# Stores held back behind scatters, eight x tiles ahead, and a reordered entry into the expert slots

## What was changed

Tables and counts: the count of five batches moves on TensorE ahead of the score transposes of the last batch, and its table on VectorE from the last batch's second period to its first. Weights: the copies of W1 and W3 into the buffers of slots 0 and 1 move from ScalarE and VectorE to GpSimd, in the last batch. ScalarE: the first half of the last exponential moves behind the copy of slot 0's transposed x, and an activation of Silu on a small tile follows the second half. VectorE divides the last batch's output ahead of slot 0's gating product. Loads: the first 20 slots' x tiles go through eight buffers instead of four. Outputs: the first 20 slots have a buffer each, and GpSimd issues one indirect DMA a slot at first (scatters on slots 0, 2, 4, 6 and 9, 11, 13, 15, stores between), each behind a wait for that slot's output copy, then two stores a slot at even slots from 10 to 16. To make room, the final read-back and sum use the memory of two attention buffers.

```diff
--- before.py
+++ after.py
@@ -28,6 +28,7 @@
 N_MID = ((B - 1) * TOPK * S - E * (P - 1)) // P - N_EARLY
 N_FIRST = N_EARLY + N_MID
 N_LATE = N_SLOTS - N_FIRST
+AHEAD = 8
 PARTS = B
 PART = NT // PARTS
 POOL_PARTS = (0, 1, 2, 3, 4)
@@ -117,7 +118,8 @@
         qm = [sb(f"qm{i}", [P, 4, S]) for i in range(2)]
         km = [sb(f"km{i}", [P, 4, WIN]) for i in range(2)]
         k_sb = [sb(f"k_sb{i}", [P, WIN]) for i in range(2)]
-        v_lane = [sb(f"v_lane{i}", [P, 4 * H, LANE]) for i in range(2)]
+        v_lanes = sb("v_lanes", [P, 2, 4 * H, LANE])
+        v_lane = [v_lanes[:, i, :, :] for i in range(2)]
         nd = sb("nd", [P, 4, 4, 32])
         negt = sb("negt", [P, 512], BF16)
         pt = sb("pt", [P, 4, 512])
@@ -165,6 +167,7 @@
         table = sb("table", [1, 2 * N_SLOTS + E + 1], I32)
 
         xt_in = [sb(f"xt_in{i}", [P, PAY]) for i in range(4)]
+        xt_first = [sb(f"xt_first{i}", [P, PAY]) for i in range(AHEAD)]
         ix_u = [sb(f"ix_u{i}", [P, 1], U32) for i in range(4)]
         ix_first = [sb(f"ix_first{i}", [P, 1], U32) for i in range(N_FIRST)]
         x_t = [sb(f"x_t{i}", [P, P]) for i in range(2)]
@@ -172,9 +175,11 @@
         act1_t = [sb(f"act1_t{i}", [P, HIDP]) for i in range(2)]
         gated_t = [sb(f"gated_t{i}", [P, HIDP]) for i in range(2)]
         y_sb = [sb(f"y_sb{i}", [P, D]) for i in range(4)]
-
-        fin_y = sb("fin_y", [P, NT, TOPK, D])
-        fin_b = sb("fin_b", [P, NT, D])
+        y_first = [sb(f"y_first{i}", [P, D]) for i in range(N_FIRST)]
+
+        fin_y = v_lanes[:, :, :, :].rearrange("p i h e -> p (i h e)")[:, 0:NT * TOPK * D].rearrange(
+            "p (t k d) -> p t k d", t=NT, k=TOPK)
+        fin_b = pt[:, :, :].rearrange("p j k -> p (j k)").rearrange("p (t d) -> p t d", d=D)
         spread = sb("spread", [P, NT, TOPK, P])
         ex = sb("ex", [P, NT])
         exd = sb("exd", [P, NT])
@@ -312,6 +317,7 @@
         padded = [sem(f"padded{i}") for i in range(2)]
 
         xt_loaded = [sem(f"xt_loaded{i}") for i in range(4)]
+        xt_first_loaded = [sem(f"xt_first_loaded{i}") for i in range(AHEAD)]
         xt_done = sem("xt_done")
         xt_copied = sem("xt_copied")
         ix_ready = sem("ix_ready")
@@ -319,6 +325,7 @@
         h3_done = sem("h3_done")
         act1_ready = sem("act1_ready")
         gated_ready = sem("gated_ready")
+        w0_copied = sem("w0_copied")
         w1_copied = sem("w1_copied")
         w3_copied = sem("w3_copied")
         ye_done = sem("ye_done")
@@ -390,13 +397,25 @@
 
         def slot_weights(eng, r, s):
 
-            if isinstance(s, int) and s in (0, N_EARLY, N_FIRST):
-                eng.wait_ge(table_ready, 1 + (0, N_EARLY, N_FIRST).index(s))
+            if isinstance(s, int) and s in (0, 2):
+                eng.wait_ge(table_ready, 1)
+            if isinstance(s, int) and s in (N_EARLY, N_FIRST):
+                eng.wait_ge(table_ready, 2 + (N_EARLY, N_FIRST).index(s))
             eng.reg_load(r, table[0:1, bass.ds(s + N_SLOTS, 1)])
 
+        def x_rows(s, q):
+
+            if isinstance(s, int) and s < N_FIRST:
+                return xt_first[s % AHEAD], xt_first_loaded[s % AHEAD], s // AHEAD * 16 + 16
+            return xt_in[q], xt_loaded[q], (s - q - N_FIRST) * 4 + 16
+
         def ranks_of(s, q):
 
             return ix_first[s] if isinstance(s, int) and s < N_FIRST else ix_u[q]
+
+        def y_rows(s, q):
+
+            return y_first[s] if isinstance(s, int) and s < N_FIRST else y_sb[q]
 
         def after(s, n):
 
@@ -434,11 +453,13 @@
 
             def load(s, r):
 
-                if after(s, 4):
-                    sp.wait_ge(xt_done, s - 3)
-                    sp.wait_ge(ix_ready, s - 3)
+                ring = AHEAD if isinstance(s, int) else 4
+                if after(s, ring):
+                    sp.wait_ge(xt_done, s - (ring - 1))
+                    sp.wait_ge(ix_ready, s - (ring - 1))
                 row = sp.value_load(table[0:1, bass.ds(s, 1)], min_val=0, max_val=N_ROWS - P)
-                sp.dma_start(xt_in[r][:, :], routed[bass.ds(row, P), :]).then_inc(xt_loaded[r], 16)
+                to, loaded, _ = x_rows(s, r)
+                sp.dma_start(to[:, :], routed[bass.ds(row, P), :]).then_inc(loaded, 16)
 
 
             sp.wait_ge(table_ready, 1)
@@ -666,11 +687,12 @@
                     if b == 0:
                         scores_t(0)
                     project_v()
+                if b == B - 1:
+                    pe.wait_ge(negt_ready, 2 * b + 1)
+                    pe.wait_ge(rows_ready, COUNTED)
+                    count(M1)
                 if 1 <= b < B:
                     scores_t(2 * b)
-                if b == B - 1:
-                    pe.wait_ge(rows_ready, COUNTED)
-                    count(M1)
                 if b + 1 < B:
                     pe.wait_ge(k_copied, b + 2)
                 if b >= 2:
@@ -758,8 +780,11 @@
 
                     pe.wait_ge(xt_copied, s + 2)
                     q = (r + 1) % 4
-                    pe.wait_ge(w1_copied, s + 2)
-                    pe.wait_ge(w3_copied, s + 2)
+                    if after(s, 1):
+                        pe.wait_ge(w1_copied, s)
+                        pe.wait_ge(w3_copied, s)
+                    else:
+                        pe.wait_ge(w0_copied, s + 2)
                     for k in range(KT):
                         last = mm(H1_BANK[n][:, k * P:(k + 1) * P], w13[q][:, k * P:(k + 1) * P], x_t[n][:, :],
                                   start=True, stop=True, skip_group_check=True)
@@ -772,10 +797,11 @@
                 if "x" in stages:
                     q = (r + 2) % 4
                     slot_weights(pe, w_at[q], s + 2)
-                    pe.wait_ge(xt_loaded[q], (s + 2 - q) * 4 + 16)
+                    rows, loaded, n_loaded = x_rows(s + 2, q)
+                    pe.wait_ge(loaded, n_loaded)
 
                     aside("before x")
-                    pe.transpose(XT_BANK[:, 0:P], xt_in[q][:, 0:D], ident).then_inc(xt_done, 1)
+                    pe.transpose(XT_BANK[:, 0:P], rows[:, 0:D], ident).then_inc(xt_done, 1)
                 if "y" in stages:
                     n = r % 2
                     pe.wait_ge(gated_ready, s + 1)
@@ -931,7 +957,8 @@
                 copy_output(2 * b)
                 if b >= 2:
                     copy_pay(b - 2)
-                exp_to(2 * b + 1, 0)
+                if b + 1 < B:
+                    exp_to(2 * b + 1, 0)
                 if b + 1 < B:
                     copy_neg_max(2 * b + 2)
                 if b + 1 < B:
@@ -976,7 +1003,7 @@
             act.wait_ge(ld_e, 16 * len(WE_PIECES))
 
             def step(s, r, stages, aside):
-                if "x" in stages:
+                if "x" in stages and after(s, 0):
                     copy_w1(s + 2, (r + 2) % 4)
                 if "h" in stages and after(s, 0):
                     silu_h1(s, r)
@@ -988,9 +1015,9 @@
                     act.copy(x_t[r % 2][:, :], XT_BANK[:, 0:P]).then_inc(xt_copied, 1)
                 if "y" in stages:
                     act.wait_ge(ye_done, s + 1)
-                    if after(s, 4):
+                    if after(s, N_FIRST + 4):
                         act.wait_ge(y_out[r], (s - r) * 4)
-                    act.copy(y_sb[r][:, :], Y_BANK[r % 2][:, 0:D]).then_inc(ye_copied, 1)
+                    act.copy(y_rows(s, r)[:, :], Y_BANK[r % 2][:, 0:D]).then_inc(ye_copied, 1)
 
                 aside("end")
 
@@ -1002,7 +1029,9 @@
                         copy_h2t(B - 1, LAST)
                 if at == "end":
                     if i == 0:
+                        exp_to(G - 1, 0)
                         exp_to(G - 1, 1)
+                        act.activation(warm[:, :], ct_sb[:, 0:1], ACT.Silu)
                     if i == 1:
                         period0(B)
                         silu_h1(-1, 3)
@@ -1262,6 +1291,10 @@
                     neg_max(2 * b + 1)
                 if b == B - 1:
                     read_counts(M1, 1)
+                    table_tiles(1, P - 1)
+                    table_sums(1)
+                    table_passed(N_EARLY)
+                    table_rows(N_EARLY, 0)
                 if b >= 1:
                     divide_output(b - 1)
                 if b >= 2:
@@ -1279,11 +1312,6 @@
                 if b == 0:
                     norm(2, 3)
                     norm_stats(8, 4)
-                if b == B - 1:
-                    table_tiles(1, P - 1)
-                    table_sums(1)
-                    table_passed(N_EARLY)
-                    table_rows(N_EARLY, 0)
                 if b >= 1:
                     add_residual(b - 1, M0)
                 if b >= 2:
@@ -1313,8 +1341,10 @@
                 dve.tensor_tensor(w_lo[:, :], ex[:, :], w_hi[:, :], ALU.mult).then_inc(w_ready, 1)
 
             def aside(i, at):
+                if i == 1 and at == "a":
+                    divide_output(B - 1)
                 if i == 1 and at == "c":
-                    period0(B)
```

(47 more changed lines are left out.)

## What the kernel has to compute

```python
x = L0_attn_x                                   # (8, 256, 128) float32
sa, ca, ga, sb, cb, gb = modulation of silu(c) @ wmod, one row a batch
h = layernorm(x) * (1 + ca) + sa
x = x + ga * windowed_attention(h)              # 16 heads of 8, chunks of 64, each sees its own and the one before
h = layernorm(x) * (1 + cb) + sb
scores = h @ Wg.T                               # 8 experts
top_vals, top_idx = top_k(scores, 2)
weights = softmax(top_vals)
h1, h3 = h @ W1[e].T, h @ W3[e].T               # hidden size 352
y_e = (silu(h1) * h3) @ W2[e].T
x = x + gb * sum_k(weights_k * y_(top_idx_k))
```

## Baseline

| what | value |
| --- | --- |
| median of 3 runs | 246.57 us (246.17 to 250.09) |
| the profiled execution's own time | 248.56 us |
| its span in the profile | 246.7 us, granted clock 0.99 |
| TensorE busy | 212.4 us (86%) |
| VectorE, ScalarE, GpSimd busy | 167.3, 133.0, 123.0 us |
| scatter of 128 rows (`routed<-pay,row_u`), issue to landing, median | 2.7 us |
| load of an x tile (`xt_in<-routed`), issue to landing, median | 1.8 us |

### One profiled run, no edit

The page is one execution under the profiler, slowest core; times in us unless marked ns, Lnnn a source line. Parts: engine busy times, 40 slices in busy tenths (PEclk is TensorE's granted clock), DMA queues, the critical chain, the costliest instruction groups (busy, mean ns, idle before and its releaser), DMA issues.

```text
span 246.7 us, 8261 instructions
## 1 busy us (share of the span) xinstructions
PE 212.4 (86%) x2901; PEld 159.8 (65%) x2902; DVE 167.3 (68%) x548; ACT 133.0 (54%) x315; POOL 123.0 (50%) x122
## 2 busy tenths in 40 slices
PE   7977798989979979789766769988999999999791
PEld 3533465554655536455444669987899999998391
DVE  5595799898799797997968168687244444353643
ACT  4255554755737556376444465545566666664810
POOL 6548162434828738378351424777634444444250
PEclk9999999999999999999999799999999999999998
DMA  6404211313204222142110211223432221211393
GB/s 203 122 13 148 62 50 40 101 52 107 74 16 121 76 86 48 60 118 76 44 46 13 58 32 33 77 76 108 110 77 67 68 63 38 57 45 35 112 323 90
DMA packets 19390, 19.40 MB, mean 79 GB/s; under 512 B 2914, under 2 KB 15334, under 8 KB 19354
## 3 DMA queue, kind: packets, MB, share of 16 engines
q1 hardware_dynamic: 16250, 14.10, 20.3%
q0 software_dynamic: 2240, 4.28, 5.3%
q10 hardware_dynamic: 864, 0.53, 0.8%
HBM read 13.03 MB, written 6.13 MB: 78 GB/s over the span
## 4 chain that ended last, share of the span: by engine, by line
PE 45%; issue 21%; DVE 12%; POOL 11%; ACT 6%; DMA 1%; DVEq 1%; ACTq 1%; POOLq 0%
PE pair L764 9%; PE pair L769 9%; PE pair L786 7%; POOL routed L1491 6%; POOL qm L1470 3%; PE pair L537 3%; DVE nd L1070 2%; ACT pt L885 2%; PE pair L593 2%; PE pair L572 2%; PE pair L839 2%; POOL rstd L1456 2%; PE pair L840 1%; DVE spread L1416 1%; DMA wmod_sb<-wmod 1%
## 5 line engine op out<-in xcount | busy, mean ns | idle before, releaser
L885 ACT ACTIVATE pt<-pair 128x1024 f32<-128x1024 f32 x32 | 33.0, 1030 | 29.4 <-PE pair L578 29.4
L1398 DVE TENSOR_TENSOR gated_t<-pair,act_t 128x384 f32<-128x384 f32 x36 | 20.0, 556 | 35.4 <-ACT act_t L964 21.1
L1070 DVE TENSOR_REDUCE nd<-pair 128x8 f32<-128x1024 f32 x32 | 37.7, 1220 | 7.0 <-PE pair L537 6.7
L1491 POOL DMA_INDIRECT routed<-pay,row_u x32 | 32.1, 1004 | 11.0 <-issue 8.0
L764 PE MATMUL pair<-x_t,w 128*128 128x128 f32 x216 | 31.9, 284 | 3.6 <-DVE w L1384 2.8
L764 PEld LDWEIGHTS pair<-x_t,w 128*128 128x128 f32 x216 | 27.5, 195 | 5.5 <-issue 3.2
L769 PE MATMUL pair<-x_t,w 128*128 128x128 f32 x216 | 30.8, 280 | 0.0
L786 PE MATMUL pair<-we_sb,gated_t 128*128 (+1 forms) x216 | 30.1, 275 | 0.2 <-DVE gated_t L1398 0.2
L1456 POOL TENSOR_TENSOR rstd<-veps,half_c 128x2 f32<-128x2 f32 x8 | 6.0, 745 | 45.2 <-DVE veps L1111 45.2
L769 PEld LDWEIGHTS pair<-x_t,w 128*128 128x128 f32 x216 | 27.7, 196 | 0.0
L786 PEld LDWEIGHTS pair<-we_sb,gated_t 128*128 128x128 f32 (+1 forms) x216 | 26.9, 191 | 0.3 <-issue 0.3
(11 more groups left out here) (174 smaller groups left out, 408.1 us busy)
## 6 DMA issues: line engine op xcount, KB each, us to landing
we_sb<-we SPq DMA_DIRECT2D x10, 311.0 KB, 3.5
xt_in<-routed SPq DMA_DIRECT2D x36, 64.5 KB, 1.8
mod_bc<-mod_rows SPq DMA_DIRECT2D x8, 256.0 KB, 3.5
fin_y<-ranked SPq DMA_DIRECT2D x8, 256.0 KB, 3.9
we_sb<-we SPq DMA_DIRECT2D x4, 310.5 KB, 3.7
out<-fin_b SPq DMA_DIRECT2D x8, 128.0 KB, 2.6
x_all<-x SPq DMA_DIRECT2D x1, 768.0 KB, 6.7
routed<-pay,row_u POOLq DMA_INDIRECT x32, 2.7
```

Of the source, the lines that this page charges most:

```text
L885: act.activation(pt[:, 2 * half:2 * half + 2, :].rearrange("p j k -> p (j k)"), src[:, :], ACT.Exp).then_inc(done, 1)
L1070: dve.tensor_reduce(nd[:, :, 2 * half:2 * half + 2, 0].rearrange("p s j -> p j s"), src[:, :].rearrange("p (j s k) -> p j s k", j=2, s=4), ...
L1398: dve.tensor_tensor(gated_t[n][:, :], H3_BANK[n][:, 0:HIDP], act1_t[n][:, :], ALU.mult).then_inc(gated_ready, 1)
L1491: pool.indirect_dma_start(routed[:, :], at, pay[e % 2][:, p, k, :], None).then_inc(scattered[e % 2], 16)
```

## Timing with the edit

Run time went up by 1.2%.

The changed kernel takes 249.95 us (median of 10 runs, 248.46 to 254.06) beside 247.59 us for the kernel before on the same chips (10 runs). The ratio is 1.0119 with a 95% interval of 1.0069 to 1.0169: slower by 2.9 us, clear of noise, though under 2%. Some executions of either kernel are in a slower state, and the ratios here leave them out, so this one is not the quotient of the two medians. The profiled execution has a span of 248.9 us against 246.7 us.

The account below looks back on a forecast made before the run. The prediction took TensorE to bound the kernel from the slots' start. It expected 3.3 us gained at the entry less 0.8 us for slot 20's wait, 2.5 us in all, giving 244.0 us, range 240.8 to 246.3 us.

Parts of the forecast that it names:

- thought likeliest: Whole kernel: a time within 2% of the kernel before, chance 0.77; faster by over 2% 0.18, slower by over 2% 0.05.
- TensorE bounds the slots and the stores are not in the way: From the slots' start: TensorE takes 2.12 us a slot with short gaps; output buffers and eight x tiles bring little.
- The entry gives 3.3 us: Entry from attention to slots: 2.25 + 1.28 - 0.2 = 3.3 us gained, moving VectorE's chain from 143.49 us forward.
- the tile's wait 2.25: Slot 0's transpose: its 2.25 us wait for its tile goes, as the table comes over 4 us sooner.
- the table load 1.28: Before slot 0's activation: the 1.28 us Silu table load now runs behind the exponential while TensorE still works.
- 0.2 for the division: VectorE at the entry: dividing the last attention output first gives back about 0.2 us of the gain.
- Slot 20 waits 0.8 us: Slot 20's tile: last scatter waits for slot 15's output, then scatter and load follow, so slot 20 waits about 0.8 us.
- a few tenths: Last scatter to slot 20's tile: allowance beyond the 4.5 us of scatter and load, for semaphores and two stores ahead.
- 4.3: Before slot 20: its transpose at 190.98 us came 4.3 us after slot 15's store went out at 186.69 us.
- The strongest way to the other side: Held scatters and stores delay slots 12 to 19 and late tiles by 2 us or more, weight copies late: 248 us.

## Review

### Why the prediction was wrong

The main cause of the slowdown is GpSimd's new order. It holds each scatter and store behind the output copy of a slot. The last scatter of rows started at 183.20 us, behind slot 15's output and two stores, and slot 20's tile can only be read once it has landed. TensorE stood idle 3.27 us for that tile, and then ran at half its clock. With GpSimd's old order put back, and everything else of the change kept, the kernel took 244.42 us beside 248.0 us for the kernel before (ratio 0.989); with the new order alone on the kernel before it took 251.21 us (ratio 1.016). In the profiles the order costs 5.6 us, and the entry gives 3.0 to 3.6 us.

The forecast was 244.0 us: 3.3 us gained at the entry less 0.8 us for slot 20's wait. Measured were 249.95 us beside 247.59 us for the kernel before (ratio 1.012): within 2%, as was thought likeliest, but on the other side. Point by point:

- **TensorE bounds the slots and the stores are not in the way.** Right for the kernel before, and wrong as a reason to neglect them: once held back, they were. In the changed kernel late outputs and ranks waited 0.5 and 1.5 us for stores behind slot 20, and TensorE about 0.6 us.
- **The entry gives 3.3 us (the tile's wait 2.25, the table load 1.28, less 0.2 for the division).** The mechanism is right, and the size near by luck. The tile's wait is gone and the table load of 1.28 us runs beside TensorE's work. But dividing the last output first cost the gating product 1.5 us, not 0.2: in the kernel before that product starts 0.6 us after its activation does, in the changed one 2.1 us after, because VectorE waits for the division's input. Against that stood a gain that the forecast did not have: behind the 2.25 us wait, slot 0's first matmuls ran at 0.50 of the clock in the kernel before. The kernel before with only the new order of GpSimd had the same 2.25 us wait and the full clock behind it, and came 1.3 us sooner to the gating product. The changed kernel reaches the gating product 3.0 us sooner than the profiled execution of the kernel before, and slot 11's first W1 product 3.6 us sooner; against the execution that kept its clock it is 1.7 and 2.2 us. With the old order of stores and scatters the whole kernel gained 1.1%, 2.7 us, with an interval of 0.4 to 1.8%.
- **Slot 20 waits 0.8 us.** This is the step that failed. The mechanism, the start of the last scatter behind slot 15's output and two stores, and the place of the wait were as forecast; the wait was 3.27 us. The forecast took 2.7 + 1.8 us for scatter and load and "a few tenths" for the rest of the chain, together 5.1 us; it was 7.1 us from the scatter's start. The rest alone was 2.15 us: SyncE, woken by the scatter, read the number of slots, entered its loop, read the slot's row and built an address before it could issue the load. When the read of the number was moved ahead of the wait, this fell to 1.12 us, the wait to 1.71 us and the kernel's ratio to the one before from 1.012 to 1.003. The load itself took 2.44 us instead of its median of 1.8 us, and the scatter 2.50 us instead of 2.7. The scatter also started 3.9 us ahead of the point where slot 20 was due, not 4.3: slot 15's output was ready at 181.80 us, and the two stores in the line held it until 183.20 us.
- **What an idle TensorE costs behind the wait was left out.** After 3.27 us of idleness its granted clock was 0.50 until about 194.2 us, and the first eighteen matmuls took 3.7 us instead of 2.0. With 14 idle matmuls put into the wait the clock stayed at 1.00 and the ratio was 1.001 instead of 1.012, though the tile was as late.
- **The strongest way to the other side** named held scatters that delay tiles by 2 us or more, and a time of 248 us. That is nearly what happened, but for one tile only; slots 12 to 19 never waited, since the last of their rows' scatters started at 160.16 us and slot 12's transpose came at 169.20 us, and GpSimd's weight copies (1.58 us for both) were in time.

The sum that holds, against the changed kernel with the old order (5.6 us less from slot 0's gating product to the last W2 matmuls): 3.27 us of wait, 1.7 us of lower clock, 0.6 us behind late stores, together 5.6 us. Less the 3.0 us of the entry up to the gating product and the 0.5 us by which the changed kernel with the old order then ran the slots faster than the kernel before, that is 2.1 us, beside 2.2 us between the two profiled spans (the read-back at the end took 0.3 us more, and the part ahead of the entry 0.3 us less) and 2.9 us in the runs.

What stays open: what eight x buffers and twenty output buffers are worth by themselves was not tried. With the old order they lie within those 0.5 us, and the changed kernel has as much already at slot 11 (3.6 us less 3.0), where the late division is enough to explain it. That the division held the gating product is read from the order of VectorE's instructions; no run moved it back.

### What to carry to other kernels

Work that is not the bottleneck has slack only up to the next transfer that depends on it. Before delaying it, follow the whole chain behind it: landing, the waiting engine's own instructions up to the issue of the next transfer, and that transfer's landing; here the middle link of 2.15 us was nearly as long as either transfer (2.50 and 2.44 us). Price an idle stretch of TensorE at more than its length: here 3.27 us of waiting brought 1.7 us of half clock. And when a queue is held back, check that it catches up before the first buffer is used again.

### What the runs showed of the hardware that was not expected

- Issuing a load whose address comes from a table costs SyncE 0.85 us from the wait's end to the issue (187.00 to 187.85 us: one read of the table, 0.28 us, and register work), and a read of a loop count with the loop's entry another 1.3 us, of which 1.0 us went away when the read was moved ahead of the wait.
- The granted clock fell to 0.50 behind idle stretches of TensorE of 3.27, 2.13, 1.91 and 1.71 us. Behind the 2.25 us wait at the entry it fell in the profiled execution of the kernel before and not in that of the kernel with the new order alone. Behind the stretch of 1.60 us ahead of an attention product at 129.56 us it did not fall in the changed kernel. With the stretch before slot 20's tile filled by 3.19 us of idle matmuls it did not fall either. The Trainium skill, TensorE: Matmul & The Clock Gate, Part 1, says of the clock's rise that its point is not tied to the kernel's start and varies from run to run; these two executions fit that, though here it is a fall that came in one and not in the other.
